# Layer-1 products of a ranking tower as quarter pieces, added by GpSimd, with the dense part and layer 3 in small tiles

### What does this kernel compute?

```python
e = jnp.stack([tbl_f[ids[:, f]] for f in range(39)], axis=1)     # 512 x 39 x 32
p = e[:, ROW, :]                                                  # 741 pairs i < j
q = e[:, COL, :]
z = jnp.einsum('bpc,apc,bpa->bp', p, w, q)                        # 512 x 741
h = jnp.concatenate([z, dense_ctx], axis=1)                       # 741 + 16 features
h = jnp.maximum(h @ W_top1 + b_top1, 0.0)                         # 757 x 512
h = jnp.maximum(h @ W_top2 + b_top2, 0.0)                         # 512 x 256
y = h @ W_top3                                                    # 256 x 1
```

### What does the change do?

- z blocks 0 to 3 are multiplied in 32 half pieces: one half (256 samples) is four products of 128 rows and 32 columns, and one half stands behind each group once its z block is there. z block 4 moves to the end, beside block 5.
- When both halves of a piece are in `spare`, ScalarE copies them to a buffer of their own in `part`, and GpSimd, behind all its gathers, adds the sixteen buffers into `h1`. VectorE takes part only in the last four additions, which wait for GpSimd.
- The dense part runs after slice 10 of the one-hot products, as four products of 16 rows on four row groups; ScalarE adds the bias. Its inputs are loaded by SyncE behind the one-hot tables.
- Blocks 5 to 7 are transposed two groups ahead, as blocks 8 and 9 were.
- Layer 2's products for output block 0 end before those of block 1. Layer 3 makes four tiles of 32 rows and 128 columns, with zero-padded weights, and the store takes row 0 of each.
- `prod` and `part` share SBUF with the tiles of the one-hot lookup.

```diff
-FLUSH = (2, 3, 5)
+PIECED = 4
-AHEAD = {n: (0 if n < 8 else 2) for n in range(NBLK)}
-AFTER = {5: 4, 6: 4, 7: 4}
+AHEAD = {n: (0 if n < 5 else 2) for n in range(NBLK)}
+DENSE_AT = 10
...
-    out += [("dense", m) for m in range(H1 // P)]
...
+        if s == DENSE_AT:
+            out.append(("dense",))
...
+    pieces = [(kt, m, half) for kt in range(PIECED) for m in range(H1 // P) for half in range(2)]
     for g in range(NG):
         for n in range(HOT, NBLK):
             if transpose_at(n) == g:
-                while layer1[0][2] != operands(layer1[0][0])[0]:
-                    out.append(("product", *layer1.pop(0)))
+                if pieces and pieces[0][2]:
+                    out.append(("piece", *pieces.pop(0)))
                 out.append(("block", n))
         out.append(("group", g))
...
-        if g == last_group(n):
-            for _ in range(AFTER.get(n, 0)):
-                out.append(("product", *layer1.pop(0)))
-        elif n > max(AFTER) and layer1 and z_group(FLUSH[layer1[0][0]] - 1) < g:
-            out.append(("product", *layer1.pop(0)))
+        if pieces and z_group(pieces[0][0]) < g:
+            out.append(("piece", *pieces.pop(0)))
...
         # GpSimd, behind the gathers
+            for u in range(len(UNITS)):
+                m = UNITS[u][2]
+                if u == 0:
+                    pool.wait_ge(pad_zeroed, 1)
+                    pool.wait_ge(h1_begun, H1 // P)
+                if u >= H1 // P:
+                    pool.wait_ge(h1_pooled, u - H1 // P + 1)
+                pool.wait_ge(spare_out, USE[UNITS[u]] + 1)
+                nc.gpsimd.tensor_tensor(h1[:, m, :], h1[:, m, :], part[:, u, :], ALU.add).then_inc(h1_pooled, 1)
...
         # ScalarE
+                elif step[0] == "dense":
+                    act.wait_ge(dense_sum, 1)
+                    for m in range(H1 // P):
+                        nc.scalar.activation(h1[:, m, :], dense_ps[m], ACT.Identity,
+                                             bias=b1[:, m:m + 1]).then_inc(h1_begun, 1)
+                elif step[0] == "piece" and step[3]:
+                    u = UNITS.index(step[:3])
+                    act.wait_ge(spare_filled, USE[step[:3]] + 1)
+                    nc.scalar.copy(part[:, u, :], spare[:]).then_inc(spare_out, 1)
...
         # VectorE
-                    nc.vector.tensor_scalar(h1[:, m, :], dense_ps[m], b1[:, m:m + 1], None,
-                                            ALU.add).then_inc(h1_begun, 1)
...
-                        nc.vector.tensor_tensor(h1[:, m, :], spare[:], h1[:, m, :], ALU.add).then_inc(spare_out, 1)
-            dve.wait_ge(spare_out, len(SPARE))
+            dve.wait_ge(h1_pooled, len(UNITS))
...
         # TensorE
-                    if j == 0 and h == 0:
-                        pe.wait_ge(h1_begun, H1 // P)
...
-                    nc.tensor.matmul(dense_ps[m], w1d[:, m * P:(m + 1) * P], dense[:], start=True,
-                                     stop=True).then_inc(dense_sum, 1)
+                    for m in range(H1 // P):
+                        rows = slice(D * m, D * m + DENSE)
+                        last = nc.tensor.matmul(dense_ps[m], w1d[rows, :], dense[rows, :], start=True, stop=True)
...
-                    last = nc.tensor.matmul(spare[:], w1[:, kt, m * P:(m + 1) * P], z[:, kt, :],
-                                            start=(kt == operands(use)[0]), stop=(kt == FLUSH[use] - 1))
+                    for c in range(Q):
+                        last = nc.tensor.matmul(spare[D * c:D * c + D, cols],
+                                                w1[:, kt, m * P + D * c:m * P + D * c + D], z[:, kt, cols],
+                                                start=True, stop=True)
...
+            pe.wait_ge(z_out, KT - 1)
+            pe.wait_ge(prod_ready, NC - 1)
+            for kt in range(PIECED, KT - 1):
+                for m in range(2):
+                    last_layer1(m, kt)
             sums(NC)
+            for kt in range(PIECED, KT - 1):
+                for m in range(2, H1 // P):
+                    last_layer1(m, kt)
             pe.wait_ge(z_out, KT)
             for m in range(H1 // P):
-                for kt in range(FLUSH[-1], KT):
...
+                last_layer1(m, KT - 1).then_inc(h1_sum, 1)
...
+            for kt, m in ((0, 0), (0, 1), (1, 0), (1, 1), (2, 0), (3, 0), (2, 1), (3, 1)):
...
-                last = nc.tensor.matmul(y_ps, w3[:, m:m + 1], h2[:, m, :], start=(m == 0), stop=(m == H2 // P - 1))
+                for c in range(BT):
+                    last = nc.tensor.matmul(y_ps[D * c:D * c + D, :], w3[:, m, :], h2[:, m, c * P:(c + 1) * P],
+                                            start=(m == 0), stop=(m == H2 // P - 1))
```

More of the change, by code:

```diff
@@ L141, in steps @@
            ("onehot", 1), ("table mid", 0), ("broadcast", 4), ("broadcast", 6)]
-    out += [("dense", m) for m in range(H1 // P)]
-    out += [("onehot", 2), ("table low", 0)]
-    out += [("table high", 1), ("onehot", 3), ("table rest", 1), ("broadcast", 8), ("broadcast", 10), ("onehot", 4),
-            ("table mid", 1)]
+    out += [("table low", 0), ("table high", 1), ("onehot", 2), ("onehot", 3), ("table rest", 1), ("broadcast", 8),
+            ("broadcast", 10), ("onehot", 4), ("table mid", 1)]
     made = 5
@@ L154, in steps @@
         out += early.get(s, [])
+        if s == DENSE_AT:
+            out.append(("dense",))
         if s + 1 in FIRST_SLICE:
             out.append(("picked", FIRST_SLICE.index(s + 1) - 1))
-    layer1 = [(use, m, kt) for use in range(len(FLUSH)) for m in range(H1 // P) for kt in operands(use)]
+    pieces = [(kt, m, half) for kt in range(PIECED) for m in range(H1 // P) for half in range(2)]
     for g in range(NG):
@@ L167, in steps @@
                 out.append(("z", kt))
-        n = GROUPS[g][0][0][0]
-        if g == last_group(n):
-            for _ in range(AFTER.get(n, 0)):
-                out.append(("product", *layer1.pop(0)))
-        elif n > max(AFTER) and layer1 and z_group(FLUSH[layer1[0][0]] - 1) < g:
-            out.append(("product", *layer1.pop(0)))
-    out += [("product", *unit) for unit in layer1]
-    return out
-def operands(use):
-    return range(FLUSH[use - 1] if use else 0, FLUSH[use])
+        if pieces and z_group(pieces[0][0]) < g:
+            out.append(("piece", *pieces.pop(0)))
+    out += [("piece", *piece) for piece in pieces]
+    return out
 STEPS = steps()
-SPARE = [s[:3] for s in STEPS if s[0] == "block" or (s[0] == "product" and s[3] == FLUSH[s[1]] - 1)]
+SPARE = [s[:3] for s in STEPS if s[0] == "block" or (s[0] == "piece" and s[3])]
 USE = {s: n for n, s in enumerate(SPARE)}
+UNITS = [s for s in SPARE if s[0] == "piece"]
+HALF = B // 2
 NORMAL_BLOCKS = NBLK - HOT
@@ L210, in tower @@
         w = sb("w_sb", [P, NSLOT, P])
-        prod = sb("prod", [P, PBANKS, B])
         z = sb("z", [P, KT, B])
         w1 = sb("w1", [P, KT, H1])
-        w1d = sb("w1d", [DENSE, H1])
-        dense = sb("dense", [DENSE, B])
+        w1d = sb("w1d", [P, P])
+        dense = sb("dense", [P, B])
         w2 = sb("w2", [P, H1 // P, H2])
-        w3 = sb("w3", [P, H2 // P])
+        w3 = sb("w3", [P, H2 // P, D])
+        y = sb("y", [P, P])
         b1 = sb("b1", [P, H1 // P])
@@ L220, in tower @@
         h1 = sb("h1", [P, H1 // P, B])
-        h2 = prod[:, 0:2]
-        y = prod[0:1, 2, :]
         ident = sb("ident", [P, P])
@@ L228, in tower, with early_sb @@
         which = sb("which", [Q * HOT, Q * HOT, P], fp16)
-        hot_ids_16 = sb("hot_ids_16", [P, Q * HOT * B], fp16)
-        table = [sb(f"table{h}", [P, Q, JS[h], D]) for h in range(HOT)]
-        table_parts = [sb(f"table_parts{h}", [P, 3, Q, JS[h], D], bf16) for h in range(HOT)]
         row_of = sb("row_of", [P, NSLICE])
-        onehot = sb("onehot", [P, OHBUF, Q * B], bf16)
+        with ExitStack() as early:
+            def early_sb(name, shape, dt=fp32):
+                return early.enter_context(nc.sbuf_tensor(name, shape, dt))
+            hot_ids_16 = early_sb("hot_ids_16", [P, Q * HOT * B], fp16)
+            table = [early_sb(f"table{h}", [P, Q, JS[h], D]) for h in range(HOT)]
+            table_parts = [early_sb(f"table_parts{h}", [P, 3, Q, JS[h], D], bf16) for h in range(HOT)]
+            onehot = early_sb("onehot", [P, OHBUF, Q * B], bf16)
+        prod = sb("prod", [P, PBANKS, B])
+        part = sb("part", [P, PIECED * H1 // P, B])
+        h2 = prod[:, 0:2]
         t_ps = ctx.enter_context(nc.psum_tensor("t_ps", [P, TBANKS, B], fp32))
@@ L237, in tower @@
         spare = ctx.enter_context(nc.psum_tensor("spare", [P, B], fp32))
-        h1_ps = [t_ps[:, m, :] for m in range(H1 // P)]
-        h2_ps = [t_ps[:, H1 // P + m, :] for m in range(H2 // P)]
-        y_ps = z_ps[0:1, :]
+        free = [(T_AT[-1] + 2 + m) % TBANKS for m in range(H1 // P)]
+        h1_ps = [t_ps[:, i, :] for i in free]
+        h2_ps = [t_ps[:, T_AT[-1] + m, :] for m in range(H2 // P)]
+        y_ps = z_ps[:, 0:P]
```

(76 more changed lines are left out.)

### What does the profiler show before the change?

The page is one execution under the profiler, slowest core; times in us unless marked ns, Lnnn a source line. Parts: engine busy times, 40 slices in busy tenths (PEclk is TensorE's granted clock), DMA queues, the critical chain, the costliest instruction groups (busy, mean ns, idle before and its releaser), DMA issues.

```text
span 212.7 us, 2851 instructions
## 1 busy us (share of the span) xinstructions
PE 179.3 (84%) x1192; PEld 49.3 (23%) x1192; DVE 151.1 (71%) x144; ACT 27.0 (13%) x36; POOL 106.7 (50%) x113
## 2 busy tenths in 40 slices
PE   3499877997887988984889588987688999999895
PEld 0132322321221221221212221221111322222340
DVE  0538999689876869943997279973899976776400
ACT  2933431200010110101000110100100110000413
POOL 4777877777777777777777777750000000000000
PEclk9999999999997999999999999999999999999999
DMA  5999500010000001000100000000000000000000
GB/s 164 374 402 374 187 9 15 13 20 13 14 14 17 12 12 14 16 12 12 15 13 15 12 15 12 15 12 0 0 2 3 0 0 0 3 0 0 0 0 0
DMA packets 6030, 9.65 MB, mean 45 GB/s; under 512 B 2825, under 2 KB 4681, under 8 KB 5890
## 3 DMA queue, kind: packets, MB, share of 16 engines
q1 hardware_dynamic: 2186, 7.60, 9.6%
q0 software_dynamic: 3456, 1.78, 5.1%
q10 hardware_dynamic: 376, 0.11, 0.3%
HBM read 9.47 MB, written 0.00 MB: 45 GB/s over the span
## 4 chain that ended last, share of the span: by engine, by line
PE 65%; DVE 26%; DMA 4%; issue 3%; ACT 1%; ACTq 1%; DVEq 0%
PE t_ps L579 28%; DVE prod L446 16%; PE z_ps L484 12%; PE spare L555 10%; DVE onehot L405 4%; DMA b<-in_b 4%; PE t_ps L595 3%; PE z_ps L526 3%; DVE h L455 2%; PE spare L545 2%; PE t_ps L534 2%; PE t_ps L588 2%; DVE table_parts L425 2%; DVE table L419 1%; PE z_ps L602 1%
## 5 line engine op out<-in xcount | busy, mean ns | idle before, releaser
L446 DVE TENSOR_TENSOR prod<-t_ps,e_blk 128x1024 f32<-128x1024 f32 (+1 forms) x91 | 112.0, 1272 | 23.5 <-PE t_ps L579 21.1
L299 POOL DMA_INDIRECT e_nat<-in_tbl,ids_sb x108 | 106.0, 981 | 34.5 <-issue 32.6
L579 PE MATMUL t_ps<-e_blk,w_sb 32*128 32x512 f32 (+1 forms) x382 | 63.4, 649 | 15.2 <-DVE prod L446 12.2
L484 PE MATMUL z_ps<-prod,select 128*32 128x512 f32 x382 | 51.5, 612 | 0.0
L579 PEld LDWEIGHTS t_ps<-e_blk,w_sb 32*128 32x128 f32 (+1 forms) x382 | 17.3, 184 | 58.2 <-DVE prod L446 45.4
L555 PE MATMUL spare<-z,w 128*128 128x512 f32 x40 | 21.4, 634 | 4.1 <-DVE h L455 4.1
L405 DVE TENSOR_SCALAR onehot<-hot_ids,row_of 128x2048 bf16<-128x2048 f16 x26 | 18.0, 750 | 0.5 <-ACT hot_ids L345 0.5
L455 DVE TENSOR_TENSOR h<-spare,h 128x512 f32<-128x512 f32 x12 | 8.3, 690 | 12.2 <-PE spare L555 12.2
L484 PEld LDWEIGHTS z_ps<-prod,select 128*32 128x32 f32 x382 | 7.8, 108 | 36.9 <-DVE prod L446 32.5
L369 ACT COPY e_blk<-spare 128x512 f32<-128x512 f32 (+1 forms) x7 | 4.1, 585 | 82.0 <-PE spare L545 82.0
L526 PE MATMUL z_ps<-onehot,table_parts 128*32 128x512 bf16 x216 | 13.5, 407 | 0.0
(11 more groups left out here) (31 smaller groups left out, 45.9 us busy)
## 6 DMA issues: line engine op xcount, KB each, us to landing
e_nat<-in_tbl,ids_sb POOLq DMA_INDIRECT x108, 2.3
w<-in_w_z SPq DMA_DIRECT2D x1, 1536.0 KB
w_sb<-in_w SPq DMA_DIRECT2D x2, 640.0 KB, 7.9
table<-in_hot_table SPq DMA_DIRECT2D x2, 512.0 KB, 4.7
w_sb<-in_w SPq DMA_DIRECT2D x1, 960.0 KB, 10.4
w_sb<-in_w SPq DMA_DIRECT2D x1, 704.0 KB, 8.3
table<-in_hot_table SPq DMA_DIRECT2D x1, 640.0 KB, 6.7
w_sb<-in_w SPq DMA_DIRECT2D x1, 576.0 KB, 14.9
```

The source lines that it names most:

```text
L299: pool.indirect_dma_start(out=e_nat[:, n - HOT, bt, f % Q, :], out_offset=None, in_=tables[ORDER[f]], in_offset=bass.IndirectOffsetOnAxis( ...
L446: nc.vector.tensor_tensor(prod[:, PROD_AT[k]:PROD_AT[k] + n, :], t_ps[:, T_AT[k]:T_AT[k] + n, :], by, ALU.mult).then_inc(prod_ready, 1)
L484: last = nc.tensor.matmul(z_ps[D * g:D * (g + 1), :], select[:, D - Q - at:2 * D - Q - at], prod[:, PROD_AT[k] + t - FIRST_TILE[k], :], st ...
L579: last = nc.tensor.matmul(t_ps[:, T_AT[k] + at, :], w[row:row + rows, slot(n, m), :], e_blk[row:row + rows, n, :], start=True, stop=True)
```

### How long did it take before?

| what | value |
| --- | --- |
| median of three runs | 214.14 us (213.29 to 214.44) |
| profiled execution, its own time | 214.55 us |
| its span in the profile | 212.7 us |
| PE busy | 179.3 us, 84% |
| DVE busy | 151.1 us, 71% |
| ACT busy | 27.0 us, 13% |
| POOL busy (to 141 us) | 106.7 us, 50% |
| chain that ended last | PE 65%, DVE 26%, DMA 4% |
| of it, layer-1 products of L555 and additions of L455 | 10% and 2% |
| first tile products, last tile products end | 41.9 us, 194.7 us |
| transposes of blocks 4 to 8 start | 62.3, 76.4, 97.4, 120.9, 136.7 us |

### What happened to the run time?

| | before | after |
| --- | --- | --- |
| median of the runs, us | 214.26 | 198.16 (197.6 to 199.34) |
| span of the profiled execution, us | 212.7 | 195.8 |
| blocks 3 to 8 transposed at, us | 41.3, 62.2, 76.3, 97.4, 120.9, 136.6 | 33.6, 54.5, 66.8, 86.8, 106.9, 128.7 |
| last tile products end, us | 194.7 | 175.2 |
| from there to the end, us | 18.0 | 20.6 |

A forecast was written before the change was run, and what follows sets the result against it. DVE multiplications (2.45 us per group of four tiles) were taken to set the pace in plain groups, and gathers to limit block starts; 214.1 - 8 - 12 + 1.2 = about 195.5, stated as 197 us with allowances, range 191 to 204.

The forecast's parts named there:

- The removed clusters and late products, 26 us, against 4 us of halves: Layer-1 products: removing three clusters (6.8, twice about 5.6 us) and eight 1.05 us products saves 26 us; 32 halves add 4.
- The gathers take part of it back: Main loop: gather arrivals limit transposes near 68, 88, 108 us and block 8 at about 128.5, so about 8 us gained.
- The new start, 4.5 us: Kernel start: bias additions ending at 18.2 us hold back the one-hot stream, which could run from about 13; about 4.5 us.
- two clusters of 5.6 us and 2 us of transposes, less about 2 us of halves: Two earlier layer-1 clusters removed, about 5.6 us each, and three copies hidden, about 2 us, against the cost of half pieces.
- Transposes two groups ahead, 2 us: Main loop: transposing two groups ahead hides three copies, saving about 2 us.
- Behind block 8, 12 us net: From block 8's transpose onward: 14 us gained, less 2 us for half pieces.
- the cluster of 6.8 us and eight products of 1.05 us: Layer-1 work removed: the cluster of four at 141.4 to 148.2 us, and eight late products in the last block.
- The end, 1.2 us net: Kernel end: a fourth z block's products add about 2.6 us; small layer-3 tiles and reordered layer 2 return 1.4.
- drains between shapes: Allowance for drains between product shapes; with GpSimd disturbing DVE, it raised the forecast from about 195.5 to 197 us.
- a GpSimd that slows VectorE: Allowance for GpSimd disturbing DVE; with drains between shapes, it raised the forecast from about 195.5 to 197 us.
- The strongest way to slower, GpSimd's additions at 4.5 us: Sixteen additions behind the last gather at 141 us, 4.5 us each, end at 213; time about 226 us; slower 0.03.

### Why was the prediction right, and which of its terms were not?

The main cause of the 16.1 us is the layer-1 products: they no longer stop the loop in which TensorE makes tiles and VectorE multiplies them. With the dense part put back as it was, so that only the layer-1 change, the earlier transposes and the new end remained, the kernel still took 197.8 us against 214.3, the whole gain. In the changed kernel, transposing blocks 5 to 7 late again changed nothing either (198.0 us). With the old start, where no transpose waits for a gather, that was not run; a late transpose left TensorE waiting 0.7 to 0.8 us for its copy, so by estimate some 2 us of the gain there could be the earlier transposes'.

Three properties of the layer-1 change share it, measured one on top of the other in kernels with the new start. With one half product behind each group, but full-width and added by VectorE, the kernel took 204.0 us, against 207.2 us with the old clusters: the place is worth 3.2 us, net of the longer end and of what else came with it (the earlier transposes, layer 3 in small tiles), and this difference is near the noise. Four narrow products instead of a full-width one gave 200.8 us, another 3.2 us: a full-width half took 0.63 us of TensorE and a narrow one, of the shape of the sums beside it, 0.43 us. ScalarE's copy and GpSimd's addition instead of VectorE's gave 198.2 us, another 2.6 us. These shares go for that order: with the old start, where the gathers do not bind, the rest of the change gave 16 us, with the new start only 9.

*The removed clusters and late products, 26 us, against 4 us of halves.* The forecast took away three clusters of full-width products with VectorE's additions between them and eight single products, and charged 32 halves 0.12 us each. The direction and the mechanism were right. In the last block the period fell from 3.11 to 2.06 us, exactly the product's 1.05 us. The price of the halves was mis-sized. Behind a group whose pace VectorE sets, a half of 0.43 us lengthened the period from 2.46 to 2.50 us, less than the 0.12 us that were forecast. But behind the group that follows block 8's transpose, where TensorE sets the pace, it cost the whole 0.43 us (2.50 us to the next group instead of 2.07). Ahead of a transpose it cost more: two halves stand there, and the transpose waits for ScalarE to copy the bank they share. Block 9's transpose, in the changed kernel and in the kernel before (timelines):

```profile
149.12 1.14 PE L594 MATMUL t_ps<-e_blk,w_sb 32*128 32x512 f32 x8
...
151.07 1.05 PE L569 MATMUL spare<-z,w 128*32 128x256 f32 x16
152.92 0.61 PE L556 MATMUL spare<-ident,e_nat 128*96 128x128 f32 x4 [0.80 <-ACT part L389]
153.46 1.14 PE L594 MATMUL t_ps<-e_blk,w_sb 32*128 32x512 f32 x8
```

```profile
162.85 1.14 PE L579 MATMUL t_ps<-e_blk,w_sb 32*128 32x512 f32 x8 [0.32 <-DVE prod L446]
...
164.92 0.64 PE L545 MATMUL spare<-ident,e_nat 128*96 128x128 f32 x4
165.49 1.14 PE L579 MATMUL t_ps<-e_blk,w_sb 32*128 32x512 f32 x8
```

From one group's tile products to the next it takes 4.34 us there instead of 2.64.

*The gathers take part of it back.* This was the term that made the sum come out, and the mechanism was right. TensorE idled 3.0, 2.8 and 0.8 us at blocks 5, 6 and 7, whose transposes came at 66.8, 86.8 and 106.9 us, each about 1.2 us ahead of the forecast 68, 88 and 108. With a quarter of the gathers left out the kernel took 190.3 us, 7.8 us less. For block 8 the close number is partly luck. Its transpose was forecast at no less than 128.5 us, so 8 us gained up to there, and came at 128.7, 8.0 us earlier. But GpSimd issued block 8's last gather here (timeline after):

```profile
124.41 0.94 POOL L301 DMA_INDIRECT e_nat<-in_tbl,ids_sb  x1 [0.30 <-issue]
```

That is 1.4 us earlier than in the kernel before, and with 2.4 us to landing the limit was 126.8 us. The transpose came 1.9 us later than that because the loop, released at block 7, needed 21.8 us up to there, and it waited at the end for ScalarE's copy.

*The new start, 4.5 us.* This step was mis-sized. Block 3 was transposed 7.7 us earlier, and the new dense part alone, put into the kernel before, took 207.2 us, 7.1 us less. The forecast let VectorE go on at about 13 us instead of 18.1; in the changed kernel it went on at 10.4 us, and the one-hot products began at 12.7 us instead of 19.1. The error did not reach the sum, since the forecast took the position of block 8 from the gathers, and these swallow the start whole. Another error hid there too: with the old dense part and no wait for a gather, blocks 3 to 8 took 87.6 us instead of 95.4, so the loop gained 7.8 us, 1.2 us of it because only the kernel before had a group at the lower clock there (3.71 us instead of 2.46), where the forecast's terms (two clusters of 5.6 us and 2 us of transposes, less about 2 us of halves) give about 11.

*Transposes two groups ahead, 2 us.* The forecast had three copies by ScalarE, of the transposed blocks 5 to 7, hidden behind other work. This step failed. Putting them back late gave the same time, 198.0 us. TensorE takes its work in order, so the early transpose of block 5 stood 3.0 us waiting for its gather with the products of two groups behind it, and such waits cancel the hidden copy. Put late, block 7's first tile products began at 109.0 us instead of about 112.5, but block 8 then waited 1.9 us for its own gathers and came only 1.2 us earlier; in the median nothing was left of it.

*Behind block 8, 12 us net.* From its transpose to the last tile products the kernel before took 58.1 us and the changed one 46.5: 11.6 us. The size is right, its parts are not: the cluster of 6.8 us and eight products of 1.05 us make 15.2 us and not 14, and the halves behind block 8's transpose, with the wait for ScalarE's copy, took 3.6 us of them and not 2.

*The end, 1.2 us net.* This term was too small: from the last tile products to the end of the span it grew by 2.6 us, from 18.0 to 20.6. The fourth z block's products cost 3.0 us, where 2.6 were forecast. The small layer-3 tiles and reordered layer 2 saved 0.9 us up to the store, not 1.4. The store then gave back 0.6 us: from its issue to the end of the span it was 1.5 us with one row of 512 values and 2.1 us with four rows of 128. The forecast had raised its sum of 195.5 to 197 us for drains between shapes and for a GpSimd that slows VectorE. VectorE was not slowed (1.233 us for a multiplication of 128x1024 beside GpSimd's additions, 1.227 us without); what came in that place is the end, 1.4 us longer than forecast. That the two cancel is luck.

*The strongest way to slower, GpSimd's additions at 4.5 us.* At that price the last of them would have held back the end. It did not come. No trace of the kernel before has such an addition, and the price was more than three times too high: they took 1.26 to 1.32 us each, began at 140.5 us and ended at 160.6, long before VectorE needed them.

### What carries over to other kernels?

When two engines alternate, look for the gap that one of them has in each period and cut side work to that size and to the array shape that stands beside it; a cluster of the same work makes both engines wait. Then ask which stream off the path, here the gathers of one queue, comes in just behind: it caps what any earlier start can give, and two edits that were worth 7 and 16 us alone were worth 16 together. A wait that an in-order engine meets ahead of work that is ready can cost as much as the latency it was to hide: here the two cancelled. And look at where side work stands: the same half cost 0.04 us in a group that VectorE paced and 0.43 us in one that TensorE paced.

### What did the runs show of the hardware?

GpSimd's addition of 128x512 float32 took 1.26 to 1.32 us, one every 1.24 us back to back, against 0.68 us of VectorE's with one input in PSUM: 1.9 times as long. The Trainium skill gives 1.96 times in "GPSIMD Engine Reference", Elementwise, for 2,048 elements; this trace is close to it.

VectorE did not slow down beside it. Its multiplications of 128x1024 between 137.9 and 152.7 us, next to GpSimd's additions, against those of the kernel before between 149.3 and 162.8 us (timelines of the changed kernel and of the kernel before):

```profile
137.85 14.80 DVE L466 TENSOR_TENSOR prod<-t_ps,e_blk 128x1024 f32<-128x1024 f32 x12
...
140.47 18.58 POOL L316 TENSOR_TENSOR h<-h,part 128x512 f32<-128x512 f32 x15
```

```profile
149.30 13.50 DVE L446 TENSOR_TENSOR prod<-t_ps,e_blk 128x1024 f32<-128x1024 f32 x11 [0.38 <-PE t_ps L579]
```

That is 1.233 us against 1.227 us each. The Trainium skill, same page, Key points, names contention for VectorE instructions in a 2-port mode or with two inputs in SBUF; these read one input from PSUM, and the trace agrees with that limit.

Two of the waits for gathers, 3.0 and 2.8 us long, are each followed by about 3.6 us in which TensorE ran at the lower of its two clocks, 1.2 GHz (granted clock 0.55 and 0.54 of full from 67.4 to 71.0 and from 87.4 to 91.0 us): its eight tile products took 2.1 and 1.9 us instead of 1.14. With the start or the gathers changed so that no transpose waited for a gather, the granted clock was full throughout. But the kernel before had such a stretch too, from 66.0 us on (granted clock 0.54 up to 69.7 us), behind idling of 0.7 and 1.3 us around one set of tile products. Timelines of the changed kernel and of the kernel before:

```profile
67.46 2.09 PE L594 MATMUL t_ps<-e_blk,w_sb 32*128 32x512 f32 x8
```

```profile
66.00 2.03 PE L579 MATMUL t_ps<-e_blk,w_sb 32*128 32x512 f32 x8 [1.30 <-DVE prod L446]
```

So the length of the wait alone doesn't explain it, and it was not settled. It costs little in the changed kernel, because both stretches lie ahead of block 7's transpose, which waits for its gathers in any case.
